# VectorE's differences one group later, and an eleventh split tile, in a recommender kernel on one core

## The chip, the cores and the metric

The kernel runs on one core of a Trainium2 chip. The metric is the device time of one execution in microseconds (us). TensorE (PE in the profile) multiplies matrices, VectorE (DVE) and ScalarE (ACT) work elementwise, GpSimd (POOL) and SyncE (SP) issue transfers here. Each engine works through its own list of instructions in order and waits on semaphores that others raise.

## What is computed

For each of 1024 samples, 39 embedding rows of 16 numbers are gathered from 39 tables. Two layers of a compressed interaction network follow, and then three dense layers:

```python
z0 = jnp.einsum('bid,bjd->bdij', x0, x0).reshape(B, D, F0 * F0)
cur0 = jax.nn.relu(jnp.einsum('bdk,kl->bld', z0, W0))
next_h, direct0 = jnp.split(cur0, 2, axis=1)
z1 = jnp.einsum('bid,bjd->bdij', x0, next_h).reshape(B, D, F0 * Fk)
cur1 = jax.nn.relu(jnp.einsum('bdk,kl->bld', z1, W1))
result = jnp.concatenate([direct0, cur1], axis=1)
z = jnp.sum(result, axis=-1)
...
h = jnp.concatenate([z, dense_ctx], axis=1)
h = jnp.maximum(h @ W_top1 + b_top1, 0.0)
h = jnp.maximum(h @ W_top2 + b_top2, 0.0)
y = h @ W_top3
```

Here F0 is 39, D is 16, and 64 of the 128 rows of the first layer (`next_h`) go into the second one.

## The kernel before, in words

The samples are cut into 32 units of 32 samples; with 16 numbers each that is 512 columns, one bank of PSUM. A round is four units, 128 samples, for which the dense layers run once.

**A unit's data.** GpSimd gathers the rows of a unit, ten indirect transfers (L149), up to four units ahead. SyncE (L206 to L241) stores them to memory, and loads them back in the layouts that the products need: `own`, `near` and `hop` for layer 0 (L175), `feat_rep` for layer 1 (L186). The hidden rows of layer 0 go to memory (L194) and come back replicated as `hid_rep` (L199). `feat_rep` and `hid_rep` have two buffers. SyncE's list is fixed: for each unit u it waits for the last plain product of unit u-1 before it loads `feat_rep` for u+1, then for the copies of `hid_rep`, then for the layer-0 products of u+2 before it loads the next `near`.

**Layer 0** of unit u+2 is worked on while layer 1 of unit u runs. VectorE makes its products in two instructions (`make_z0`, L334), TensorE multiplies seven tiles (`layer0`, L400), ScalarE applies relu (`relu0`, L252), VectorE sums over 16 columns (`sum0`, L371).

**Layer 1** of a unit is 20 tiles of 128 products by 512 columns, in four groups (t = 0 to 3) of five tiles. ScalarE first copies a row set of `hid_rep` to PSUM (`move_hidden`, L272, two buffers `hid_ps`). The tiles of a group are of two kinds. The plain tiles are multiplied as they are, in f32. The split tiles are taken apart into two parts in the format f32r: VectorE makes the product `zs` (`make_split`, L349), ScalarE rounds it to `z_hi` (`round_hi`, L265), VectorE makes the difference `z_lo` = `zs` - `z_hi` (`make_lo`, L363). The weights of these tiles lie ready in two parts as well, and TensorE makes three multiplications: `w_hi` by `z_hi`, `w_lo` by `z_hi`, `w_hi` by `z_lo` (`layer1`, L411). `SPLIT` says how many tiles of each group are split: 2, 3, 2 and 3, ten of twenty; the others are plain (`make_plain`, L356).

**The order on VectorE** (L383 to L396) is written out by hand. For each unit: the products of layer 0 for unit u+2; then for each group the split products, the plain products, the differences; the sum of the previous unit's layer 1 (`sum1`, L375) after group 1; the sum of layer 0 of unit u+2 at the end. A group's difference waits for ScalarE's rounding of the same group.

**The order on ScalarE** (L297 to L318), for each unit: copy 1, rounding 0, relu of the previous unit's layer 1, copy 2, rounding 1, relu of layer 0 of unit u+2, in three of four units a part of the dense layers, copy 3, rounding 2, copy 0 of the next unit, rounding 3. A copy waits until the plain products of two groups before are made, a rounding until TensorE is done with the group three before.

**The order on TensorE** (L466 to L476), for each unit: in three of four units a dense layer, layer 0 of unit u+2, then the four groups: plain tiles, the two products with `z_hi`, the product with `z_lo`.

Buffers: `zs` two, `zp`, `z_hi` and `z_lo` three each. `make_split` waits for the difference two groups before, `make_plain` until TensorE has used the plain products three groups before, `make_lo` until it has used the split ones three groups before.

Of the kernel before, what the change touches and what calls it, by code (L numbers as in the profile page):

```python
# [25 lines left out]

GI, SI = 8, 5
GJ, TJ = 16, 4
SPLIT = (2, 3, 2, 3)
PLAIN = tuple(SI - n for n in SPLIT)  # L30
SMAX, PMAX = max(SPLIT), max(PLAIN)
NSPLIT, NPLAIN = sum(SPLIT), sum(PLAIN)
S_AT = [sum(SPLIT[:t]) for t in range(TJ)]
P_AT = [sum(PLAIN[:t]) for t in range(TJ)]
# [7 lines left out]
def tower(nc, table, ids, id_base, w0_ij, w0_ji, w1_split, w1_plain, dense_t, w_top1, b_top1, w_top2, b_top2,  # L42
# [8 lines left out]
    with ExitStack() as ctx:  # L51
# [89 lines left out]
        @block.gpsimd  # L141
        def _(pool):
            pool.wait_ge(rows_made, 1)
            for u in range(UNITS):
                q = u % RU
                if u >= RU:
                    pool.wait_ge(x_stored[q], 16 * FB * (u // RU))
                for g in range(FG):
                    nc.gpsimd.indirect_dma_start(  # L149
                        emb[q][:, g, :], None, table,  # L150
                        bass.IndirectOffsetOnAxis(ids_sb[:, u * FG + g:u * FG + g + 1], 0)).then_inc(gathered[q], 16)
# [96 lines left out]
        def _(act):  # L248
# [16 lines left out]
            def round_hi(u, t):  # L265
                n = TJ * u + t
                act.wait_ge(zs_made, n + 1)
                if n >= HI_BUFS:
                    act.wait_ge(split_used, n - HI_BUFS + 1)
                nc.scalar.activation(z_hi[n % HI_BUFS][:, 0:SPLIT[t], :], zs[n % ZS_BUFS][:, 0:SPLIT[t], :], ACT.Copy).then_inc(hi_made, 1)  # L270

# [52 lines left out]
        @block.vector  # L324
        def _(dve):
            dve.wait_ge(ids_in, 32)
            nc.vector.tensor_tensor(ids_sb[:].rearrange("p (u g) -> p u g", g=FG), ids_sb[:].rearrange("p (u g) -> p u g", g=FG),
                                    base_sb[:].unsqueeze(1).broadcast_to([P, UNITS, FG]), ALU.add).then_inc(rows_made, 1)
            dve.wait_ge(w0_in, 32)
            nc.vector.tensor_tensor(w0_sb[:], w0_sb[:], w0_back, ALU.add).then_inc(w0_folded, 1)  # L330
            dve.wait_ge(w1_rounded, 1)
            nc.vector.tensor_tensor(w1_lo[:], w1_whole, w1_hi[:].bitcast(f32), ALU.subtract).then_inc(w1_parted, 1)

            def make_z0(u):  # L334
                dve.wait_ge(pair_in, 32 * (u + 1))
                if u:
                    dve.wait_ge(cur0_done, u)
                else:
                    dve.wait_ge(w0_folded, 1)
                nc.vector.tensor_tensor(z0[:, 0:NEAR, :], near[:],  # L340
                                        own[:].unsqueeze(1).broadcast_to([PAIR0, NEAR, U]), ALU.mult).then_inc(z0_made, 1)
                dve.wait_ge(hop_in, 16 * (u + 1))
                nc.vector.tensor_tensor(z0[:, NEAR:, :], near[:, 0:FAR, :],  # L343
                                        hop[:].unsqueeze(1).broadcast_to([PAIR0, FAR, U]), ALU.mult).then_inc(z0_made, 1)

            def hidden(u, t, n):
                return hid_ps[t % 2][:].unsqueeze(1).broadcast_to([P, n, U])

            def make_split(u, t):  # L349
                n = TJ * u + t  # L350
                if n >= ZS_BUFS:
                    dve.wait_ge(lo_made, n - ZS_BUFS + 1)
                nc.vector.tensor_tensor(zs[n % ZS_BUFS][:, 0:SPLIT[t], :], feat_rep[u % 2][:, 0:SPLIT[t], :],  # L353
                                        hidden(u, t, SPLIT[t]), ALU.mult).then_inc(zs_made, 1)

            def make_plain(u, t):  # L356
                n = TJ * u + t
                if n >= ZP_BUFS:
                    dve.wait_ge(zp_used, n - ZP_BUFS + 1)
                nc.vector.tensor_tensor(zp[n % ZP_BUFS][:, 0:PLAIN[t], :], feat_rep[u % 2][:, SPLIT[t]:, :],  # L360
                                        hidden(u, t, PLAIN[t]), ALU.mult).then_inc(zp_made, 1)

            def make_lo(u, t):  # L363
                n = TJ * u + t
                dve.wait_ge(hi_made, n + 1)
                if n >= LO_BUFS:
                    dve.wait_ge(split_used, n - LO_BUFS + 1)
                nc.vector.tensor_tensor(z_lo[n % LO_BUFS][:, 0:SPLIT[t], :], zs[n % ZS_BUFS][:, 0:SPLIT[t], :],  # L368
                                        z_hi[n % HI_BUFS][:, 0:SPLIT[t], :].bitcast(f32), ALU.subtract).then_inc(lo_made, 1)

            def sum0(u):  # L371
                dve.wait_ge(act0_done, u + 1)
                nc.vector.tensor_reduce(top0[0:HALF, u * S:(u + 1) * S], act0[u % 2][0:HALF, :].rearrange("p (s d) -> p s d", d=DIM), AX.X, ALU.add).then_inc(sum0_done, 1)  # L373

            def sum1(u):  # L375
                dve.wait_ge(act1_done, u + 1)
                nc.vector.tensor_reduce(top1[:, u * S:(u + 1) * S], act1[u % 2][:].rearrange("p (s d) -> p s d", d=DIM), AX.X, ALU.add).then_inc(sum1_done, 1)  # L377

            make_z0(0)
            make_z0(1)  # L380
            sum0(0)
            sum0(1)
            for u in range(UNITS):  # L383
                if u + 2 < UNITS:
                    make_z0(u + 2)
                dve.wait_ge(feat_in[u % 2], 16 * (u // 2 + 1))
                for t in range(TJ):
                    dve.wait_ge(hid_moved, TJ * u + t + 1)
                    make_split(u, t)
                    make_plain(u, t)  # L390
                    make_lo(u, t)
                    if u and t == 1:
                        sum1(u - 1)
                if u + 2 < UNITS:
                    sum0(u + 2)
            sum1(UNITS - 1)  # L396

        @block.tensor
# [138 lines left out]
```

## Time and profile before

| what | us |
|---|---|
| median of 3 runs | 817.58 |
| lowest and highest of them | 813.52 and 819.26 |
| the profiled execution, its own time | 816.54 |
| span of that execution, first to last instruction | 814.7 |
| VectorE busy in the span | 708.2 (87%) |
| TensorE busy in the span | 748.2 (92%) |
| ScalarE busy in the span | 281.2 (35%) |
| GpSimd busy in the span | 482.1 (59%) |

All times of the rows below are microseconds from the first instruction, unless marked ns. An operand reads out<-in with the program's names, buffer numbers left out, and L with a number is a line of the kernel. A matrix multiplication's end is modelled in the profile, its start is recorded. Exact f32 multiplications have two records a tile.

### The profile page before, as it was taken

To read this page: it belongs to the slowest core of one execution; us is meant where nothing else is said; L and a number is where in the kernel's file an instruction comes from. 1 tells how busy PE (TensorE), PEld (TensorE's weight loads), DVE (VectorE), ACT (ScalarE), POOL (GpSimd) and SP (SyncE) were. 2 spreads that over 40 slices of the span, in tenths; PEclk is the share of its full clock that TensorE was granted. 3 is DMA by queue.
4 is the path that set the end of the run, shared out by engine and by line. 5 is a ranking of instruction groups with operands and counts; after the bars stand their busy time and mean duration, and the time that the engine had idled before them with its cause. 6 is when DMAs were issued, how large, how long until landed. Compare 5 with 4: busy or idle time off the path is not lost.

```text
span 814.7 us, 6956 instructions
## 1 busy us (share of the span) xinstructions
PE 748.2 (92%) x2352; PEld 423.0 (52%) x2352; DVE 708.2 (87%) x515; ACT 281.2 (35%) x378; POOL 482.1 (59%) x324
## 2 busy tenths in 40 slices
PE   0643999999999999999999999999999999999987
PEld 0211555555655555555655555555655555555644
DVE  1122899999999999999999999999999999999993
ACT  1000343333343443334343443334343444334442
POOL 6777788888878676787676766876876400000000
PEclk9866999999999999999999999999999999999997
DMA  4656888877777778877777778887777777875500
GB/s 120 145 139 147 206 204 205 203 191 168 167 182 178 177 174 193 201 194 163 172 175 182 182 172 187 203 193 179 161 177 181 179 175 176 198 195 121 119 0 0
DMA packets 81351, 136.14 MB, mean 167 GB/s; under 512 B 52155, under 2 KB 58734, under 8 KB 69380
## 3 DMA queue, kind: packets, MB, share of 16 engines
q1 hardware_dynamic: 71076, 133.06, 67.4%
q0 software_dynamic: 10240, 2.64, 3.2%
q8 instruction: 18, 0.29, 0.2%
q14 instruction: 17, 0.14, 0.1%
HBM read 128.84 MB, written 8.20 MB: 168 GB/s over the span
## 4 chain that ended last, share of the span: by engine, by line
DVE 60%; issue 17%; ACT 12%; DMA 5%; POOL 2%; PE 2%; SPq 1%; DVEq 0%; ACTq 0%
DVE zs L353 22%; ACT z_hi L270 12%; DVE z_lo L368 9%; DVE zp L360 9%; DVE z L340 8%; DVE z L343 6%; DVE top L377 3%; DVE low L373 2%; POOL emb L149 2%; DMA emb<-table,ids_sb 1%; DMA x_dram<-emb 1%; DMA near<-x_dram 1%; DMA h_dram<-act 1%; PE cur L419 1%; DMA x_dram<-x_dram 1%
## 5 line engine op out<-in xcount | busy, mean ns | idle before, releaser
L149 POOL DMA_INDIRECT emb<-table,ids_sb x320 | 481.9, 1506 | 158.9 <-issue 91.7
L270 ACT ACTIVATE z_hi<-zs 128x1024 fp32r<-128x1024 f32 (+1 forms) x128 | 162.9, 1272 | 429.2 <-DVE zs L353 429.2
L419 PE MATMUL cur<-zp,w_sb 128*128 128x512 f32 x640 | 296.8, 594 | 2.6 <-DVE zp L360 2.6
L368 DVE TENSOR_TENSOR z_lo<-zs,z_hi 128x1024 fp32r<-128x1024 f32 (+1 forms) x128 | 190.4, 1487 | 28.6 <-ACT z_hi L270 28.6
L360 DVE TENSOR_TENSOR zp<-feat_rep,hid_ps 128x1536 f32<-128x1536 f32 (+1 forms) x128 | 188.9, 1476 | 0.0
L353 DVE TENSOR_TENSOR zs<-feat_rep,hid_ps 128x1024 f32<-128x1024 f32 (+1 forms) x128 | 188.8, 1475 | 0.0
L419 PEld LDWEIGHTS cur<-zp,w_sb 128*128 128x128 f32 x640 | 119.7, 189 | 120.8 <-issue 106.3
L424 PE MATMUL cur<-z_hi,w_hi 128*128 128x512 f32 x320 | 177.8, 555 | 0.0
L405 PE MATMUL cur<-z,w_sb 117*128 117x512 f32 x256 | 122.3, 622 | 36.3 <-DVE z L340 36.3
L425 PE MATMUL cur<-z_hi,w_lo 128*128 128x512 f32 x320 | 126.5, 395 | 0.0
L340 DVE TENSOR_TENSOR z<-near,own 117x2048 f32<-117x2048 f32 x32 | 72.8, 2275 | 44.9 <-DMA near<-x_dram 44.9
L405 PEld LDWEIGHTS cur<-z,w_sb 117*128 117x128 f32 x256 | 48.3, 199 | 93.4 <-issue 74.7
L428 PE MATMUL cur<-z_lo,w_hi 128*128 128x512 f32 x320 | 95.7, 396 | 0.0
L278 ACT ACTIVATE hid_ps<-hid_rep 128x512 f32<-128x512 f32 x128 | 76.4, 597 | 45.4 <-DVE zp L360 25.0
L408 PE MATMUL cur<-z,w_sb 117*128 117x512 f32 x192 | 87.6, 592 | 0.0
L424 PEld LDWEIGHTS cur<-z_hi,w_hi 128*128 128x128 f32 x320 | 60.5, 189 | 39.2 <-issue 27.5
L425 PEld LDWEIGHTS cur<-z_hi,w_lo 128*128 128x128 f32 x320 | 60.3, 189 | 39.1 <-issue 30.6
L428 PEld LDWEIGHTS cur<-z_lo,w_hi 128*128 128x128 f32 x320 | 60.2, 188 | 14.7
L408 PEld LDWEIGHTS cur<-z,w_sb 117*128 117x128 f32 x192 | 36.5, 190 | 45.9 <-issue 45.9
L343 DVE TENSOR_TENSOR z<-near,hop 117x1536 f32<-117x1536 f32 x32 | 55.8, 1744 | 0.0
L257 ACT ACTIVATE act<-cur 128x512 f32<-128x512 f32 x32 | 18.6, 581 | 34.0 <-PE cur L408 34.0
L462 PE MATMUL out_ps<-w_sb 117*128 117x512 f32 x16 | 9.7, 775 | 22.2 <-DMA x_dram<-emb 22.2
(24 smaller groups left out, 174.4 us busy)
## 6 DMA issues: line engine op xcount, KB each, us to landing
feat_rep<-x_dram SPq DMA_DIRECT2D x32, 1280.0 KB, 8.6
hid_rep<-h_dram SPq DMA_DIRECT2D x32, 1024.0 KB, 12.7
near<-x_dram SPq DMA_DIRECT2D x32, 936.0 KB
own<-x_dram SPq DMA_DIRECT2D x32, 234.0 KB
hop<-x_dram SPq DMA_DIRECT2D x32, 234.0 KB
emb<-table,ids_sb POOLq DMA_INDIRECT x320
h_dram<-act SPq DMA_DIRECT2D x32, 128.0 KB
x_dram<-emb SPq DMA_DIRECT2D x128, 20.0 KB
```

Of the source, the lines that this page charges most:

```text
L149: nc.gpsimd.indirect_dma_start(emb[q][:, g, :], None, table, bass.IndirectOffsetOnAxis(ids_sb[:, u * FG + g:u * FG + g + 1], 0)).then_inc( ...
L270: nc.scalar.activation(z_hi[n % HI_BUFS][:, 0:SPLIT[t], :], zs[n % ZS_BUFS][:, 0:SPLIT[t], :], ACT.Copy).then_inc(hi_made, 1)
L340: nc.vector.tensor_tensor(z0[:, 0:NEAR, :], near[:], own[:].unsqueeze(1).broadcast_to([PAIR0, NEAR, U]), ALU.mult).then_inc(z0_made, 1)
L353: nc.vector.tensor_tensor(zs[n % ZS_BUFS][:, 0:SPLIT[t], :], feat_rep[u % 2][:, 0:SPLIT[t], :], hidden(u, t, SPLIT[t]), ALU.mult).then_inc ...
L360: nc.vector.tensor_tensor(zp[n % ZP_BUFS][:, 0:PLAIN[t], :], feat_rep[u % 2][:, SPLIT[t]:, :], hidden(u, t, PLAIN[t]), ALU.mult).then_inc( ...
L368: nc.vector.tensor_tensor(z_lo[n % LO_BUFS][:, 0:SPLIT[t], :], zs[n % ZS_BUFS][:, 0:SPLIT[t], :], z_hi[n % HI_BUFS][:, 0:SPLIT[t], :].bitc ...
L405: nc.tensor.matmul(cur0[u % 2][:], w0_sb[:, t, :], z0[:, t, :], start=t == 0, stop=False)
L408: last = nc.tensor.matmul(cur0[u % 2][:], w0_sb[:, t, :], z0[:, t, :], start=False, stop=t == TILES0 - 1)
L419: last = nc.tensor.matmul(bank[:], w1_sb[:, P_AT[t] + s, :], zp[n % ZP_BUFS][:, s, :], start=t == 0 and s == 0, stop=False)
L424: nc.tensor.matmul(bank[:], w1_hi[:, S_AT[t] + s, :], z_hi[n % HI_BUFS][:, s, :], start=False, stop=False)
L425: nc.tensor.matmul(bank[:], w1_lo[:, S_AT[t] + s, :], z_hi[n % HI_BUFS][:, s, :], start=False, stop=False)
L428: last = nc.tensor.matmul(bank[:], w1_hi[:, S_AT[t] + s, :], z_lo[n % LO_BUFS][:, s, :], start=False, stop=t == TJ - 1 and s == SPLIT[t] - 1)
```

## The change

Two things are changed. In the loop over groups, VectorE makes a group's differences one group later: after the split products of the next group and ahead of its plain products. The differences of the last group of a unit come after the sum of layer 0, at the unit's end, and `sum1` moves from group 1 to group 2. And group 2 has three split tiles and two plain ones in place of two and three, so eleven of the twenty tiles are split; the weights are cut accordingly by the same constants. The lists of the other engines are the same, with the new counts.

```diff
-SPLIT = (2, 3, 2, 3)
+SPLIT = (2, 3, 3, 3)
...
                 for t in range(TJ):
                     dve.wait_ge(hid_moved, TJ * u + t + 1)
                     make_split(u, t)
+                    if t:
+                        make_lo(u, t - 1)
                     make_plain(u, t)
-                    make_lo(u, t)
-                    if u and t == 1:
+                    if u and t == 2:
                         sum1(u - 1)
                 if u + 2 < UNITS:
                     sum0(u + 2)
+                make_lo(u, TJ - 1)
             sum1(UNITS - 1)
```

## Rows read from the trace of the kernel before

**Rows 1.** The chain of work that ended last, by engine and by line.

```profile
DVE 60%; issue 17%; ACT 12%; DMA 5%; POOL 2%; PE 2%; SPq 1%; DVEq 0%; ACTq 0%
```

**Rows 2.** Waits: engine and line, waited for: us in total, times, longest.

```profile
DVE z L340 <- DMA near<-x_dram: 44.9, 3, 20.3
PE cur L405 <- DVE z L340: 36.3, 13, 13.4
...
DVE z_lo L368 <- ACT z_hi L270: 28.6, 64, 2.1
...
PEld cur L419 <- DVE zp L360: 6.4, 13, 1.9
```

**Rows 3.** Timeline of VectorE, unit 14: start, duration, instruction, [idle before].

```profile
401.54 1.20 DVE L353 TENSOR_TENSOR zs<-feat_rep,hid_ps 128x1024 f32<-128x1024 f32 x1
...
402.67 1.74 DVE L360 TENSOR_TENSOR zp<-feat_rep,hid_ps 128x1536 f32<-128x1536 f32 x1
...
404.33 1.21 DVE L368 TENSOR_TENSOR z_lo<-zs,z_hi 128x1024 fp32r<-128x1024 f32 x1
...
405.47 1.74 DVE L353 TENSOR_TENSOR zs<-feat_rep,hid_ps 128x1536 f32<-128x1536 f32 x1
...
407.13 1.20 DVE L360 TENSOR_TENSOR zp<-feat_rep,hid_ps 128x1024 f32<-128x1024 f32 x1
...
408.76 1.76 DVE L368 TENSOR_TENSOR z_lo<-zs,z_hi 128x1536 fp32r<-128x1536 f32 x1 [0.42 <-ACT z_hi L270]
...
410.43 0.68 DVE L377 TENSOR_REDUCE top<-act 128x32 f32<-128x512 f32 x1
...
411.03 1.21 DVE L353 TENSOR_TENSOR zs<-feat_rep,hid_ps 128x1024 f32<-128x1024 f32 x1
...
420.53 2.27 DVE L340 TENSOR_TENSOR z<-near,own 117x2048 f32<-117x2048 f32 x1
...
422.73 1.74 DVE L343 TENSOR_TENSOR z<-near,hop 117x1536 f32<-117x1536 f32 x1
...
424.39 1.21 DVE L353 TENSOR_TENSOR zs<-feat_rep,hid_ps 128x1024 f32<-128x1024 f32 x1
```

**Rows 4.** Units 14 to 17: us; busy of PE, PEld, DVE, ACT, POOL; clock; DMA.

```profile
401.54:492.97 91.43, 90.96 (x293) 51.98 (x292) 88.06 (x65) 34.78 (x47) 67.14 (x42) 1.00 0.78 181
```

**Rows 5.** Timeline of TensorE beside the same unit: start, duration to the last end.

```profile
399.80 1.61 PE L448 MATMUL out_ps<-h,wt_sb 128*128 128x128 f32 x13
...
401.25 3.60 PE L405 MATMUL cur<-z,w_sb 117*128 117x512 f32 x8
...
404.69 2.74 PE L408 MATMUL cur<-z,w_sb 117*128 117x512 f32 x6
...
407.26 2.74 PE L419 MATMUL cur<-zp,w_sb 128*128 128x512 f32 x6
...
410.77 0.62 PE L428 MATMUL cur<-z_lo,w_hi 128*128 128x512 f32 x2
...
411.24 1.88 PE L419 MATMUL cur<-zp,w_sb 128*128 128x512 f32 x4
```

**Rows 6.** Groups by line and shape on ScalarE: busy us, mean ns | idle before.

```profile
L270 ACT ACTIVATE z_hi<-zs 128x1536 fp32r<-128x1536 f32 x64 | 95.1, 1486 | 137.8 <-DVE zs L353 137.8
...
L278 ACT ACTIVATE hid_ps<-hid_rep 128x512 f32<-128x512 f32 x128 | 76.4, 597 | 45.4 <-DVE zp L360 25.0 <-DMA hid_rep<-h_dram 16.6
...
L270 ACT ACTIVATE z_hi<-zs 128x1024 fp32r<-128x1024 f32 x64 | 67.8, 1059 | 291.3 <-DVE zs L353 291.3
...
L257 ACT ACTIVATE act<-cur 128x512 f32<-128x512 f32 x32 | 18.6, 581 | 34.0 <-PE cur L408 34.0
...
L283 ACT ACTIVATE h<-top_ps,bt_sb 128x128 f32<-128x128 f32 x32 | 9.1, 373 | 3.1 <-PE top_ps L440 3.1
```

**Rows 7.** Timeline at the end of unit 0: copy on ScalarE, last difference on VectorE.

```profile
96.00 0.60 ACT L278 ACTIVATE hid_ps<-hid_rep 128x512 f32<-128x512 f32 x1 [4.53 <-DVE zp L360]
...
98.04 1.81 DVE L368 TENSOR_TENSOR z_lo<-zs,z_hi 128x1536 fp32r<-128x1536 f32 x1 [2.06 <-ACT z_hi L270]
```

## The prediction

> **What bounds the kernel now.** I read the chain of waits first. 60% of it is VectorE, and no line of TensorE has more than 1% [rows 1]: time follows the order in which VectorE makes its products. "Issue" (17%) and the ScalarE part (12%) lie between VectorE instructions, as the next views show. The waits come second. In the steady part VectorE has one kind only, 64 times: `make_lo`, 28.6 us in all, for ScalarE's rounding (L270) of the same group [rows 2]. Its three long waits for `near` belong to the start. TensorE in its turn waits for VectorE 13 times at layer 0 and 13 times at layer 1 [rows 2]: it has no backlog that would set the pace, but little to spare either.
>
> The third view is VectorE's own timeline over one unit (the reader should look at distances from start to start, not at durations) [rows 3]. From split product to split product it is 424.39 - 401.54 = 22.85 us. I call S the split products, P the plain ones, L the differences; "small" is two tiles (128x1024), "large" three (128x1536). Distances:
> - S small 1.13 (401.54 to 402.67), S large 1.66 (405.47 to 407.13)
> - P large 1.66 (402.67 to 404.33), P small 1.63 (407.13 to 408.76), of which 0.42 is the wait
> - L small 1.14 (404.33 to 405.47), L large 1.67 (408.76 to 410.43)
> - each sum 0.60, the layer-0 products 2.20 and 1.66.
>
> Two small and two large groups give 5.58 (S) + 6.58 (P) + 5.62 (L) + 1.20 + 3.86 = 22.84 us: the unit is nothing but VectorE's instructions and two stalls. The next start regularly lies about 0.07 us before the end of the instruction in front of it (402.67 against 401.54 + 1.20), except at the stall. A small P without a stall should therefore take 1.13, as a small S does, and one stall costs 1.63 - 1.13 = 0.50, not 0.42.
>
> Fourth, TensorE. Over four units (91.43 us, granted clock 1.00, its 2.4 GHz level) it was busy 90.96 [rows 4]; busy ends are modelled, so I count passes. An exact f32 tile is two passes (six stand for the three tiles of P0, from 407.26), (404.69 - 401.25)/8 = 0.43 us each; a split tile is three passes of (411.24 - 410.77)/2 = 0.235 us; a pass of the final layers (399.80 to 401.25, 13 of them) is 0.112 us [rows 5]. A unit has 34 exact passes (7 layer-0 tiles, 10 plain) and 30 split ones: 14.6 + 7.05 = 21.6 us. Four units and the round's 36 short passes: 86.5 + 4.0 = 90.6 of 91.4 us. TensorE is only 1% behind VectorE as a bound.
>
> **The change part by part.**
>
> *L one group later.* Today L(t) stands right behind P(t). After a three-tile S the small P gives ScalarE 1.2 us for a rounding of 1.49 us [rows 6], hence the stall, two a unit. With the change S(t+1) lies between as well. From the start of S(0), with the distances above, the new order is S0 0, P0 1.13, S1 2.79, L0 4.45, P1 5.59, S2 6.72, L1 8.38, P2 10.05, sum 11.18, S3 11.78, L2 13.44, P3 15.11, sum 16.24, L3 16.84, z 18.51 to 22.37. ScalarE's queue is copy(2), rounding 1, relu0 (and at times the final layers' outputs), copy(3), rounding 2, copy of the next unit, rounding 3. With 0.60 a copy, 0.58 a relu, four times 0.37 for the final layer, 1.06 a small rounding and 1.49 a large one [rows 6] the roundings end near 2.3, 6.0, 10.2 and 14.9 in the unit; the L's begin at 4.45, 8.38, 13.44 and 16.84. Every margin is 1.9 us or more, against the 0.4 us by which rounding was late. So both stalls go: -1.00 us a unit. What is late next is nothing on VectorE: copy(3) must be there at 11.78, and with TensorE no later than now it is there by 8.7 in the worst of four units (6.0 + 0.58 + 1.5 + 0.60). S(n) waits for L(n-2), which now has just one instruction between them, P(n-1) of at least 1.13 us; I cost that at nothing.
>
> *Eleven tiles split in place of ten.* Group 2 goes from two and three to three and two. S grows and P shrinks by the same 0.53; L goes from small to large, +0.53 us a unit. ScalarE gets +0.43, off the path. TensorE changes two exact passes for three split ones: 0.705 - 0.86 = -0.155 us.
>
> *The two together.* VectorE's unit: -1.00 + 0.53 = -0.47, so 22.38 us. Bounds: twelve of sixteen joints between VectorE instructions become ones that the trace does not have (S to L, L to P, P to S, P to sum, sum to L, L to z). All eight kinds that it does have overlap by about 0.07 to 0.08 us. From below I allow 0.02 more overlap each (another -0.2 a unit), from above none at all (+0.95 a unit, the slower rival below); I take the same overlap, since no kind in the trace lacks it.
>
> The Trainium skill speaks against this, in "VectorE: DVE Perf Modes", section "The DRAIN you can't avoid": after each VectorE operation the next does not start until the pipe has emptied, except where it is not held. The rows show starts before the end of the instruction in front, so the trace sides with the exception. By the bare rule a stall is worth its 0.42 only and the larger L 0.55, so -0.29 a unit and some 807 us; the sum here goes by the rows.
>
> *TensorE behind it.* Its unit is now 32 x 0.43 + 33 x 0.235 = 21.5 us; a round 85.9 + 4.0 = 89.9 us, against VectorE's 4 x 22.38 = 89.5. It trails by 0.4 us more each round, some 3 us over seven and a half rounds, on top of the 2.9 us by which it is behind in the unit shown (P0 ends at about 404.4, its first pass is at 407.26) [rows 3, 5]. What that could block: relu0 of two units on stands in ScalarE's queue before copy(3), and with 2.7 us of work from it to copy(3)'s end it must start by about 9.1 in the unit. TensorE's layer 0 ends as its first plain pass begins, at 2.8 plus the lag; a lag up to 6.2 us costs nothing, and I expect 5 to 6 at the worst unit. In the last two units TensorE has no layer 0 (14 x 0.43 = 6.0 us) while VectorE loses 3.86 and one 0.60 sum, so TensorE takes back 3.5 to 4 us and VectorE sets the end again.
>
> *Start, end, queues.* In unit 0 rounding 3 sits behind a copy that starts at 96.00, 4.5 us after the copy before could have let it go, as it needs the hidden rows of unit 1 from memory; L3 starts at 98.04 [rows 7]. That transfer does not depend on VectorE here, so unit 0 gains only the 0.60 sum that now lies ahead of L3. In unit 31 P3 ends at 16.3 in either order (sums of the same distances), and what follows is the same: nothing. SP waits for P3, z and the copies; P3 and z come at the same place in the unit, so each transfer has its lead within half a microsecond. POOL's gathers run ahead by several units and are not touched.
>
> Sum: 30 units x 0.47 = 14.1, plus 0.6: 14.7 us. The profiled execution took 816.5 us with a span of 814.7; after it 800.0 of span, 801.8 in all. The median of the runs is 1.0 us above that execution, so I predict **803 us**.
>
> **Rivals.**
>
> 1. *TensorE becomes the bound.* It is within 0.5% by the count. If it kept no idle time a round would be 89.9 us, 1.5 less than now: 7.5 rounds, 11 us, 806. If it also kept today's 0.8 us of waiting a round (new ones are possible: L2 ends 15.1 in the unit, 0.8 after its roundings' passes would, if TensorE had no lag), 90.7: 5 us, 812. For it: the 26 waits show a lag near zero once a round. Against it: a lag that grows 0.4 a round hides these waits, and the end takes it back.
>
> 2. *The stall stays in another form.* L waits for ScalarE as before at one group in the unit, because rounding is queued behind relu and copy, which wait for TensorE: 0.50 a unit, gain gone, 817. It decides from a lag of 6.2 us; then VectorE cannot be slower than TensorE's pace, so it hardly costs more. Against it: 1.9 us margins. That the reorder does nothing is the same case with the same price.
>
> 3. *Slower: the new joints lose their overlap.* Place: the twelve new joints of each unit. Price 0.08 each, 0.95 a unit; less the gain, +0.48 x 30 = +14: 832. It decides from six joints on (6 x 0.08 = 0.47). For it: none of the twelve is in the trace, and S now follows another product without a difference between. Against it: overlap is alike at products from PSUM, differences from SBUF and sums. The skill's rule named above would, taken bare, want this at every joint, old ones too.
>
> **How the numbers follow.** Forecast (both stalls gone, VectorE sets the pace; 799 to 806): 0.66. Rival 1 (805 to 812): 0.18. Rival 2 (about 817): 0.10. Rival 3: 0.04; the rest, 0.02, is more overlap than seen. The range 798 to 811 holds the forecast and nearly all of rival 1. About 1% (8 us) is what a measurement of this kernel can tell from no change. Faster by more than that (below 809.4): 0.66 + 0.14 + 0.02 = 0.82; within it: 0.04 + 0.09 = 0.13; slower: rival 3 and 0.01 of rival 2, 0.05.
>
> **What would show it right or wrong.** Right: `make_lo` has no wait for ScalarE but in unit 0, VectorE's unit is 22.4 us from S0 to S0, small P takes 1.13, TensorE's waits in the middle become fewer and its lag grows by about 0.4 us a round, and the chain is still VectorE. Wrong: units of 22.5 us and more with VectorE waiting for `cur0` or for roundings (rivals 1 and 2), distances that equal durations at the new joints (rival 3), or a chain that turns to TensorE's passes well before the last unit.

## The result and the profile after

The changed kernel took 801.58 us (median of four runs, 801.14 to 804.78), beside 816.15 us for the kernel before in the same comparison. The ratio is 0.9831, 95% interval 0.9808 to 0.9855: 1.7% faster. The forecast was 803, range 798 to 811. The profiled execution took 801.14 us with a span of 799.35; worked out were 801.8 and 800.0. Three of the four runs had a mean granted clock of 0.979 and spans of 799.4 to 800.1 us, the fourth 0.973 and 803.0.

The timeline of VectorE in the changed kernel, unit 14 (columns as in [rows 3]):

```profile
395.75 1.20 DVE L353 TENSOR_TENSOR zs<-feat_rep,hid_ps 128x1024 f32<-128x1024 f32 x1
396.88 1.73 DVE L360 TENSOR_TENSOR zp<-feat_rep,hid_ps 128x1536 f32<-128x1536 f32 x1
398.54 1.74 DVE L353 TENSOR_TENSOR zs<-feat_rep,hid_ps 128x1536 f32<-128x1536 f32 x1
400.21 1.21 DVE L368 TENSOR_TENSOR z_lo<-zs,z_hi 128x1024 fp32r<-128x1024 f32 x1
401.34 1.20 DVE L360 TENSOR_TENSOR zp<-feat_rep,hid_ps 128x1024 f32<-128x1024 f32 x1
402.47 1.73 DVE L353 TENSOR_TENSOR zs<-feat_rep,hid_ps 128x1536 f32<-128x1536 f32 x1
404.14 1.74 DVE L368 TENSOR_TENSOR z_lo<-zs,z_hi 128x1536 fp32r<-128x1536 f32 x1
405.81 1.20 DVE L360 TENSOR_TENSOR zp<-feat_rep,hid_ps 128x1024 f32<-128x1024 f32 x1
406.94 0.67 DVE L377 TENSOR_REDUCE top<-act 128x32 f32<-128x512 f32 x1
407.53 1.73 DVE L353 TENSOR_TENSOR zs<-feat_rep,hid_ps 128x1536 f32<-128x1536 f32 x1
...
412.00 0.67 DVE L373 TENSOR_REDUCE low<-act 64x32 f32<-64x512 f32 x1
412.59 1.74 DVE L368 TENSOR_TENSOR z_lo<-zs,z_hi 128x1536 fp32r<-128x1536 f32 x1
414.26 2.27 DVE L340 TENSOR_TENSOR z<-near,own 117x2048 f32<-117x2048 f32 x1
...
418.13 1.20 DVE L353 TENSOR_TENSOR zs<-feat_rep,hid_ps 128x1024 f32<-128x1024 f32 x1
```

No idle time stands in brackets any more. A small P takes 401.34 to 402.47, 1.13 us, where it took 1.63 with its stall [rows 3]; the large L takes 1.67 (404.14 to 405.81). Every start still lies 0.06 to 0.08 us before the end in front of it, at the new joints (S to L, L to P, P to S, P to sum, sum to L, L to z) too. From S to S the unit is 418.13 - 395.75 = 22.38 us, the number that was worked out; the starts within the unit, too, lie within 0.01 us of those worked out.

The waits of the changed kernel (engine and line, waited for: us in total, times, longest):

```profile
PE cur L407 <- DVE z L340: 33.7, 6, 15.0
...
PEld cur L421 <- DVE zp L360: 2.3, 7, 0.4
...
DVE z_lo L368 <- ACT z_hi L270: 2.0, 1, 2.0
```

`make_lo` waited 64 times, 28.6 us [rows 2]; now once, in unit 0. TensorE's waits for VectorE have halved in number. The busy times over units 14 to 17 (columns as in [rows 4]):

```profile
395.75:485.27 89.52, 89.52 (x295) 52.46 (x294) 89.52 (x66) 37.24 (x47) 77.33 (x41) 1.00 0.78 185
```

Before, VectorE was busy 88.06 of 91.43 us and TensorE 90.96 [rows 4]. Now both are busy all the time (matmul ends are modelled, so for TensorE this says only that the profile shows no gap). The chain of waits has changed sides:

```profile
PE 78%; DVE 7%; DMA 7%; issue 3%; POOL 2%; SPq 2%; ACT 0%; DVEq 0%
```

It had DVE 60% and PE 2% [rows 1]. In the changed kernel it follows TensorE's matmuls back to about 170 us and VectorE only ahead of that. Whether this makes TensorE the bound is the question of the experiments.

Where the 15.40 us of span went, by the first split product of units 1 and 31 (104.24 and 781.81 before, 104.80 and 768.15 after): up to unit 1 it lost 0.56, over thirty units it gained 14.22 (0.474 a unit), and from unit 31 to the end it gained 1.74.

### The profile page after: what moved, and what is told of

Same layout as the page of the kernel before. It is cut to its first block, busy times and chain, and to the rows that moved or that the text cites. A ratio compares the mean times of both kernels' runs of the same rounds, so it can differ in the third digit from the quotient of the medians.

```text
span 799.4 us, 7020 instructions
## 1 busy us (share of the span) xinstructions
PE 738.2 (92%) x2384; PEld 428.4 (54%) x2384; DVE 720.1 (90%) x515; ACT 299.9 (38%) x378; POOL 551.9 (69%) x324
## 4 chain that ended last, share of the span: by engine, by line
PE 78%; DVE 7%; DMA 7%; issue 3%; POOL 2%; SPq 2%; ACT 0%; DVEq 0%
PE cur L421 27%; PE cur L407 11%; PE cur L430 9%; PE cur L427 9%; PE cur L426 9%; PE cur L410 8%; POOL emb L149 2%; DVE zs L353 2%; DVE z_lo L368 2%; DMA near<-x_dram 2%; PE out_ps L450 2%; PE top_ps L442 2%; DMA x_dram<-emb 2%; DMA emb<-table,ids_sb 1%; DMA h_dram<-act 1%
## 5 line engine op out<-in xcount | busy, mean ns | idle before, releaser
L149 POOL DMA_INDIRECT emb<-table,ids_sb x320 | 551.7, 1724 | 100.7 <-issue 97.2
L270 ACT ACTIVATE z_hi<-zs 128x1536 fp32r<-128x1536 f32 (+1 forms) x128 | 176.7, 1380 | 302.4 <-DVE zs L353 302.1
L421 PE MATMUL cur<-zp,w_sb 128*128 128x512 f32 x576 | 268.6, 593 | 0.0
L368 DVE TENSOR_TENSOR z_lo<-zs,z_hi 128x1536 fp32r<-128x1536 f32 (+1 forms) x128 | 205.7, 1607 | 2.0 <-ACT z_hi L270 2.0
L353 DVE TENSOR_TENSOR zs<-feat_rep,hid_ps 128x1536 f32<-128x1536 f32 (+1 forms) x128 | 205.1, 1603 | 0.2 <-ACT hid_ps L278 0.2
L426 PE MATMUL cur<-z_hi,w_hi 128*128 128x512 f32 x352 | 190.2, 540 | 0.0
L360 DVE TENSOR_TENSOR zp<-feat_rep,hid_ps 128x1024 f32<-128x1024 f32 (+1 forms) x128 | 171.1, 1337 | 0.0
L421 PEld LDWEIGHTS cur<-zp,w_sb 128*128 128x128 f32 x576 | 108.6, 189 | 101.0 <-issue 90.5
L427 PE MATMUL cur<-z_hi,w_lo 128*128 128x512 f32 x352 | 139.3, 396 | 0.0
L430 PE MATMUL cur<-z_lo,w_hi 128*128 128x512 f32 x352 | 103.2, 396 | 0.0
```

Of the source, the lines that this page charges most:

```text
L149: nc.gpsimd.indirect_dma_start(emb[q][:, g, :], None, table, bass.IndirectOffsetOnAxis(ids_sb[:, u * FG + g:u * FG + g + 1], 0)).then_inc( ...
L421: last = nc.tensor.matmul(bank[:], w1_sb[:, P_AT[t] + s, :], zp[n % ZP_BUFS][:, s, :], start=t == 0 and s == 0, stop=False)
L426: nc.tensor.matmul(bank[:], w1_hi[:, S_AT[t] + s, :], z_hi[n % HI_BUFS][:, s, :], start=False, stop=False)
L427: nc.tensor.matmul(bank[:], w1_lo[:, S_AT[t] + s, :], z_hi[n % HI_BUFS][:, s, :], start=False, stop=False)
L430: last = nc.tensor.matmul(bank[:], w1_hi[:, S_AT[t] + s, :], z_lo[n % LO_BUFS][:, s, :], start=False, stop=t == TJ - 1 and s == SPLIT[t] - 1)
```

## The experiments

All are compared by their spans, which leave out the same 1.8 us, and by the ratio of their times to the kernel before. One caution: the first unit begins when a transfer lands, and S0 of unit 1 lay between 103.3 and 105.5 us in all these runs, whatever the change; up to 2 us of a span are that. Where a microsecond matters I count from S0 of unit 1 to the end.

**The parts alone.** The new order with ten split tiles:

```diff
-SPLIT = (2, 3, 3, 3)
+SPLIT = (2, 3, 2, 3)
```

> The new order alone, ten split tiles as before. My theory: VectorE's unit would be 22.38 - 0.54 = 21.84 us if it set the pace, but TensorE's round grows by four times 0.16 to 90.7 us, 22.67 a unit, and now sets it. Span some 802 us (799.4 of the changed kernel, plus 32 x 0.16 = 5.2, less about 3 that TensorE idles in its first units there), 804 in all; VectorE begins to wait for TensorE, by way of ScalarE. Rival, VectorE sets the pace in the changed kernel: 799.4 - 31 x 0.54 = 783 of span.

Measured: span 800.9, median 805.15 us, ratio 0.9877 (0.9841 to 0.9913). The busy row over units 14 to 17, VectorE's wait and ScalarE's queue ahead of it:

```profile
390.79:481.51 90.72, 90.72 (x293) 52.28 (x292) 87.65 (x65) 34.66 (x47) 76.70 (x47) 1.00 0.77 183
```

```profile
583.41 0.60 ACT L257 ACTIVATE act<-cur 128x512 f32<-128x512 f32 x1 [5.13 <-PE cur L410]
583.90 0.62 ACT L288 ACTIVATE h<-out_ps,bt_sb 128x128 f32<-128x128 f32 x2
584.40 0.61 ACT L278 ACTIVATE hid_ps<-hid_rep 128x512 f32<-128x512 f32 x1
...
585.05 1.76 DVE L353 TENSOR_TENSOR zs<-feat_rep,hid_ps 128x1536 f32<-128x1536 f32 x1 [0.95 <-ACT hid_ps L278]
```

A round lasts 90.72 us with TensorE busy throughout (90.7 expected) and VectorE busy 87.65. VectorE runs units of 21.84 us until TensorE is 7 to 8 us behind, and then waits along the path that the prediction named: S3 for copy 3, that copy for relu0, relu0 for TensorE's layer 0. So the new order alone brings most of the gain, and hands the bound to TensorE. What the eleventh tile adds is small: from S0 of unit 1 to the end it is 697.5 us here and 694.6 in the changed kernel, and the intervals of the two ratios (0.9841 to 0.9913, 0.9808 to 0.9855) overlap.

The eleventh tile alone, in the old order:

```diff
-SPLIT = (2, 3, 2, 3)
+SPLIT = (2, 3, 3, 3)
```

> The eleventh split tile alone, in the old order. My theory: group 2 gets a stall of 0.50 us like the other groups of three, and its difference grows by 0.54; a unit is 22.86 + 1.04 = 23.90 us on VectorE, span 814.7 + 32 x 1.04 = 848, 850 in all, with three waits of 0.42 for ScalarE's rounding in each unit. Rival, TensorE's count matters more than VectorE's: 32 x 0.16 = 5 us faster than before.

Measured: span 844.0, median 846.22 us, ratio 1.0379 (1.0338 to 1.0421). VectorE's unit is 23.90 us as expected, with a third stall:

```profile
568.93 1.22 DVE L360 TENSOR_TENSOR zp<-feat_rep,hid_ps 128x1024 f32<-128x1024 f32 x1
570.57 1.76 DVE L368 TENSOR_TENSOR z_lo<-zs,z_hi 128x1536 fp32r<-128x1536 f32 x1 [0.42 <-ACT z_hi L270]
```

The small P holds VectorE for 570.57 - 568.93 = 1.64 us where it takes 1.13 without the wait. Of the 4 us between 844 and 848 half is my count: thirty units bear the difference (31.1 us), not 32. The rest is an S0 of unit 1 that came 0.6 us earlier, and 1.3 us less from S0 of unit 31 to the end (TensorE's clock, last section). TensorE's 5 us less show nowhere in the units. The two parts are not additive: -13.8 us of span alone, +29.3 alone, -15.4 together.

**Which engine binds the changed kernel.** These three runs leave out work that the result needs; they only ask which engine sets the time. First less work for VectorE (the edit of `sum0`; `sum1` is cut in the same way):

```diff
-                nc.vector.tensor_reduce(top0[0:HALF, u * S:(u + 1) * S], act0[u % 2][0:HALF, :].rearrange("p (s d) -> p s d", d=DIM), AX.X, ALU.add).then_inc(sum0_done, 1)
+                nc.vector.tensor_reduce(top0[0:HALF, u * S:u * S + 2], act0[u % 2][0:HALF, 0:2 * DIM].rearrange("p (s d) -> p s d", d=DIM), AX.X, ALU.add).then_inc(sum0_done, 1)
```

> The changed kernel with less for VectorE and the same for TensorE: the two sums of a unit take 2 of its 32 samples each (the other sums are left out, their places are zeroed at the start). About 0.45 us less a sum, 0.9 a unit. My theory: both engines are within 1% of each other and TensorE is the one that ends last, so only the idle time of TensorE's first units goes, 3 to 4 us: span near 796. Rival, VectorE still sets the pace: 31 x 0.9 = 28 us less, 771.

Measured, over four units of that run (columns as in [rows 4]):

```profile
390.25:480.28 90.03, 90.03 (x297) 52.99 (x296) 85.76 (x66) 36.43 (x47) 66.24 (x40) 1.00 0.77 183
```

With VectorE relieved a round lasts 90.03 us: TensorE's own pace, 0.51 above VectorE's 89.52 in the changed kernel.

Then less for TensorE:

```diff
-                        nc.tensor.matmul(bank[:], w1_lo[:, S_AT[t] + s, :], z_hi[n % HI_BUFS][:, s, :], start=False, stop=False)
+                        if t < TJ - 1 or s:
+                            nc.tensor.matmul(bank[:], w1_lo[:, S_AT[t] + s, :], z_hi[n % HI_BUFS][:, s, :], start=False, stop=False)
```

> The changed kernel with less for TensorE and the same for VectorE: one of the eleven products of w_lo with z_hi is left out in each unit, 0.233 us. My theory: VectorE's unit of 22.38 us is then the bound again, TensorE's lag no longer grows (its round becomes 89.1 us against 89.5), and the end comes earlier by the 0.7 us that TensorE is late in the last unit, no more: span 798.7. Rival, TensorE is the bound for most of the run, as the chain of waits has it (78%): 27 x 0.233 = 6 us less, 793.

Then both edits together:

> Both engines relieved: sums of 2 of 32 samples each on VectorE and one product of w_lo with z_hi less a unit on TensorE (both left out as in the two runs before). My theory: with VectorE out of the way each TensorE pass counts, 32 x 0.233 = 7.5 us below the run with small sums alone: span 789. Rival, the gain of TensorE's part is as small as it was alone (0.4 us): 796.

| kernel | span | from S0 of unit 1 to the end | ratio to before, interval |
|---|---|---|---|
| changed kernel | 799.4 | 694.6 | 0.9831, 0.9808 to 0.9855 |
| less for VectorE | 796.6 | 691.8 | 0.9787, 0.9752 to 0.9822 |
| less for TensorE | 799.0 | 693.7 | 0.9828, 0.9778 to 0.9878 |
| both | 787.4 | 684.1 | 0.9693, 0.9665 to 0.9721 |

Relieving VectorE gives 2.8 us of span and TensorE 0.3, relieving both 11.9; from S0 of unit 1 it is 2.7, 0.8 and 10.5. The intervals of the first three overlap; only the last is clear of them. Against the run with small sums, TensorE's pass gives 9.1 us, of which 1.4 is an earlier start; 7.7 remain, 7.5 were expected. The two engines bind together. The chain of the run with less for TensorE shows how little its share says in such a tie:

```profile
PE 66%; DVE 15%; DMA 9%; issue 5%; SPq 2%; POOL 1%; ACT 0%; DVEq 0%
```

TensorE still has 66% of the chain there, although VectorE sets the time: units of 22.38 us as before, and the last one ends 0.78 us sooner after its S0 (30.42 against 31.20).

**One tile more.**

```diff
-SPLIT = (2, 3, 3, 3)
+SPLIT = (3, 3, 3, 3)
```

> The changed kernel with a twelfth split tile (three in every group). My theory: VectorE's unit becomes 22.38 + 0.54 = 22.92 us and it sets the pace alone; 31 units more of 0.54: span 799.4 + 16.7 = 816, 818 in all, about the time of the kernel before. TensorE waits in every unit. Rival, TensorE is the bound throughout: 32 x 0.16 = 5 us less, 794 of span.

Measured: span 820.7, median 822.31 us, ratio 1.0070 (1.0049 to 1.0091). VectorE's unit is 22.91 us as expected, but unit 26 is 4.4 us longer, most of what 816 falls short by. Its copy waits for a load, and L3 for the rounding behind it:

```profile
696.01 0.60 ACT L278 ACTIVATE hid_ps<-hid_rep 128x512 f32<-128x512 f32 x1 [9.07 <-DMA hid_rep<-h_dram]
...
698.05 1.76 DVE L368 TENSOR_TENSOR z_lo<-zs,z_hi 128x1536 fp32r<-128x1536 f32 x1 [4.17 <-ACT z_hi L270]
```

The waits of SyncE's queue from 600 to 700 us tell why the load was issued late: it stood behind a store that waited for gathers.

```profile
SPq L166 <- DMA emb<-table,ids_sb: 50.4, 3, 22.4
```

GpSimd's own timeline in that run:

```profile
415.76 2.25 POOL L149 DMA_INDIRECT emb<-table,ids_sb  x1 [0.30 <-issue]
418.31 6.96 POOL L149 DMA_INDIRECT emb<-table,ids_sb  x1 [0.30 <-issue]
```

A gather that takes 0.94 us elsewhere lasts until 425.27, 0.8 us after VectorE's run of L3 and two layer-0 products (418.84 to 424.44). Nine gathers fit into a unit that needs ten. The end of a gather group, some 37 us after the S0 of seven units earlier at first, came up to 93 us after it late in the run. The changed kernel already stood at this limit: in the four units above GpSimd was busy 77.33 us, and between its 41 instructions lay no more than the usual 0.30 us each, which fills the 89.52.

I then put the last difference ahead of `sum0`, with twelve and with eleven tiles, so that a sum stands between it and the layer-0 products again:

```diff
+                make_lo(u, TJ - 1)
                 if u + 2 < UNITS:
                     sum0(u + 2)
-                make_lo(u, TJ - 1)
```

> Twelve split tiles as in that run before, with the last difference of a unit ahead of sum0, so that a sum again stands between it and the two layer-0 products. There a gather beside difference, product, product took 6.96 us, GpSimd finished 9 gathers a unit where 10 are needed, fell from 40 to 88 us behind its place, and a load of hid_rep came 4.2 us late in unit 26 (span 820.7). My theory: with the sum between, GpSimd gets its ten gathers done in a unit, nothing comes late, VectorE's unit stays 22.92 us, span 816. Rival, the late load has another cause (memory traffic): 820 again.

> The changed kernel (eleven tiles) with the last difference ahead of sum0. My theory: the same time within 1 us (span 799.4), as GpSimd is not late there, only 33 us behind the place where it was 10 us before; it regains that place, near 10 us. Rival, GpSimd's slower gathers cost the changed kernel time already: 2 us or more faster.

Measured, twelve tiles: span 820.9, ratio 1.0104 (1.0071 to 1.0137); the gather took 6.96 us as before, nine a unit, and a load came late in unit 22. My remedy failed: a 0.6 us sum does not let the gather in. That late gathers delay the load is read from the waits; what would speed the gathers up stays open. Eleven tiles: span 800.0, ratio 0.9842 (0.9803 to 0.9880), the same time as expected, but the gathers ended 38 us after the S0 of seven units earlier, not 10.

**GpSimd for a part of the differences.** To relieve both engines in earnest, GpSimd makes the differences of one group in place of VectorE (its semaphore replaces VectorE's where that group is waited for), and twelve or fourteen tiles are split:

```diff
+            def last_lo(u):
+                n = TJ * u + TJ - 1
...
+                subtract(nc.gpsimd, n).then_inc(lo_pool, 1)
...
+                if u >= AHEAD:
+                    last_lo(u - AHEAD)
```

> GpSimd makes the differences of group 3, behind the gathers of five units on, and twelve tiles are split (three in each group). VectorE's unit: 22.38 + 0.54 - 1.67 = 21.25 us; TensorE's round falls by 0.64 from 90.0 to 89.4, 22.35 a unit. My theory: TensorE at its own pace from the start, as in the run with small sums (796.6), less 32 x 0.16 = 5: span 791. That holds if GpSimd takes under some 5 us for a difference of three tiles, beside 17.2 us of gathers in a unit; how long it takes no run shows yet. Rival, GpSimd is too slow or holds VectorE up: 800 or more.

> The same with fourteen split tiles (3, 3, 4, 4). VectorE's unit 21.25 + 0.53 = 21.8 us, TensorE's round 89.4 - 1.3 = 88.1, 22.0 a unit: both engines are near each other again. My theory: 791 - 32 x 0.32 = 781 of span. Rival, GpSimd's difference of four tiles and its gathers together pass 22 us a unit: 790 or more.

Measured: spans 811.8 and 875.8 where 791 and 781 were expected, ratios 0.9974 (0.9952 to 0.9996) and 1.0765 (1.0733 to 1.0796). GpSimd and VectorE with twelve tiles:

```profile
418.42 1.21 DVE L386 TENSOR_TENSOR zp<-feat_rep,hid_ps 128x1024 f32<-128x1024 f32 x1
418.48 3.48 POOL L152 TENSOR_TENSOR z_lo<-zs,z_hi 128x1536 fp32r<-128x1536 f32 x1 [2.97 <-issue]
419.55 0.67 DVE L398 TENSOR_REDUCE low<-act 64x32 f32<-64x512 f32 x1
...
420.15 3.96 DVE L366 TENSOR_TENSOR z<-near,own 117x2048 f32<-117x2048 f32 x1
```

GpSimd was fast enough, 3.48 us. But the layer-0 product, 2.27 us by itself [rows 3], ended 2.15 us after GpSimd's difference did (424.11 against 421.96): by these times it stood still until GpSimd was done. The plain product and the sum beside it kept their 1.21 and 0.67. VectorE's unit was 22.91 us, 1.7 above the 21.25 worked out, which is what that one product lost. With fourteen tiles it took 5.49 us and the unit 24.98. So I moved GpSimd's part to group 1, beside products with one operand in PSUM, with a third `zs` buffer:

```diff
-AHEAD = 5
+AHEAD, GP = 5, 1
-                n = TJ * u + TJ - 1
+                n = TJ * u + GP
```

> Twelve split tiles, GpSimd makes the differences of group 1 in place of group 3, and zs has three buffers. In the run with group 3 GpSimd's difference took 3.48 us and VectorE's first layer-0 product, with two operands in SBUF, grew from 2.27 to 3.95 us beside it. Here the difference can begin 6.1 us into the unit (rounding 1), and until some 12 us VectorE has products with one operand in PSUM and a sum. My theory, that only instructions with two SBUF operands are held up: VectorE's unit is near 21.3 us, TensorE sets the pace with 22.35, span 791. Rival, any VectorE instruction beside GpSimd's difference is held up: up to 3.5 us a unit, span above 810 again.

> The same with fourteen split tiles (3, 4, 4, 3). GpSimd took 4.57 us for a difference of four tiles, from 6.1 to some 10.7 us in the unit, still ahead of VectorE's next difference. VectorE's unit is near 21.8 us, TensorE's 22.35 - 0.32 = 22.0: span 791 - 10 = 781. Rival, GpSimd starts late behind its gathers and meets VectorE's next difference, or TensorE waits for it: 790 or more.

Measured: spans 840.1 and 857.4, again far from the 791 and 781 expected, ratios 1.0357 (1.0315 to 1.0399) and 1.0570 (1.0527 to 1.0613). With twelve tiles:

```profile
426.50 3.48 POOL L152 TENSOR_TENSOR z_lo<-zs,z_hi 128x1536 fp32r<-128x1536 f32 x1
...
426.79 4.83 DVE L152 TENSOR_TENSOR z_lo<-zs,z_hi 128x1536 fp32r<-128x1536 f32 x1
```

GpSimd came late behind its gathers and met VectorE's next difference, which lasted 4.83 us in place of 1.74: VectorE's unit became 24.3 us where it is 21.2 without that, and GpSimd's gathers and difference together fill those 24.3. With fourteen tiles VectorE also waited for copies, and TensorE for GpSimd's differences (40.4 us in nine waits from 200 to 700 us), as the rival had it. I found no complete version clearly faster than the changed kernel: ten, eleven and twelve split tiles give 800.9, 799.4 and 820.7 us of span in the new order.

## Why the prediction was right

**The stall.** Priced at 0.50 us instead of the 0.42 that the wait says, from starts instead of durations. Right: P small is 1.13 with the wait gone, 1.64 with it. The Trainium skill's rule in "VectorE: DVE Perf Modes", section "The DRAIN you can't avoid", taken bare, would have given some 807 us by the prediction's estimate; the trace (starts 0.06 to 0.08 us before the end in front) sides with the exception that the section names.

**Margins of 1.9 us for the roundings.** Right while TensorE is not far behind: one wait, in unit 0. The run with ten tiles showed the limit too. I put it at a lag of 6.2 us for the unit with the longest dense part. There, in such a unit and at 6.65 us, S3 began 0.08 us late; at 8.1, in a unit with a shorter dense part, VectorE waited 0.96. In the changed kernel the lag in units with the longest dense part grew to 5.9 us (unit 29), so the run ended just ahead of that limit.

**The eleventh tile**, +0.53 us on VectorE, -0.155 on TensorE. Right: 22.38 us a unit, and the difference between ten and eleven tiles on VectorE is 22.38 - 21.84 = 0.54.

**The new joints.** Right: same overlap. Rival 3 fell.

**TensorE's lag.** 0.4 us a round was expected; it is 0.5 (in the first groups of units 8 and 28 TensorE begins 2.5 and 5.0 us behind, five rounds apart). The count itself was rounded short: 32 x 0.43 + 33 x 0.235 is 21.515, so a round is 90.1, not 89.9, and 90.03 was measured with VectorE relieved.

**"VectorE sets the end again."** Wrong, small in price, and it did not follow from my own numbers: a lag of 5 to 6 us less the 3.5 to 4 that TensorE takes back leaves some 2 us. The sizes held: the lag in the first group was 5.88 us in unit 29 and 2.43 in unit 31, so 3.45 were taken back. TensorE began the last group 0.71 us late, where it was 0.21 before; the relu of the last unit starts 21.05 us after its S0, against 20.53. So the end is TensorE's, and the chain with it, back to 170 us: a sign that I had named for the prediction being wrong came true. It was a bad sign to choose. VectorE's units set the pace, 22.38 us each without a wait from unit 1 to unit 28, and a pass less for TensorE in each unit gained 0.3 us. Rival 1 was right that TensorE has no idle time left, not in the price: its 806 charged each round with TensorE's 90 us, but a TensorE that trails VectorE by up to 6 us and takes more than half of it back in the last units hardly costs its excess.

**Gathers "not touched".** Wrong, and by luck without a price here. In the kernel before, a gather group ended 10 to 12 us after the S0 of seven units earlier, from unit 13 on; in the changed kernel 33 us after it. A price shows only with the twelfth tile.

**Unit 0 and the end.** Two terms were missed and nearly cancel, which is luck. Unit 0 was to gain 0.6; up to unit 1 it lost 0.56, since VectorE began 0.7 us later, and the unit itself gained only 0.1, as the copy waited for `hid_rep`:

```profile
97.19 0.60 ACT L278 ACTIVATE hid_ps<-hid_rep 128x512 f32<-128x512 f32 x1 [6.25 <-DMA hid_rep<-h_dram]
...
99.23 1.76 DVE L368 TENSOR_TENSOR z_lo<-zs,z_hi 128x1536 fp32r<-128x1536 f32 x1 [1.95 <-ACT z_hi L270]
```

After unit 31 nothing was to change; 1.74 us went: +0.52 for TensorE's lateness, -2.26 in the dense layers of the last round (next section but one). Sum: +0.56 - 14.22 + 0.52 - 2.26 = -15.40; worked out were -14.7. The units alone, 14.22 against 14.1, are where the prediction held; of the end, 2.26 us are not shown to come from the change.

## What to carry to other kernels

Read what a stall costs from the distance between starts: the overlap of neighbours goes with it (0.50 for a wait of 0.42). When a change speeds up the bound engine, count the next one in passes before you name the gain: here the order alone would have stopped at TensorE, and one tile moved from one engine to the other made both end together. In such a tie the chain of waits names one engine with 78%, yet relieving it alone gave 0.3 us and relieving both 11.9. And look at the engines off the path: the change left GpSimd no slack, and the next tile ran into that.

## What the runs showed of the hardware

**TensorE's clock at the end.** The 16 short passes of the second dense layer in the last round took 3.78 us before (from 807.28) and 2.05 after (from 794.03), which is 1.73 of the 2.26 us above. The granted clock of these stretches, before:

```profile
806.00:811.20 5.20, 3.83 (x17) 3.49 (x16) 0.00 (x0) 1.25 (x5) 0.00 (x0) 0.50 0.00 0
```

and after:

```profile
792.80:796.20 3.40, 2.05 (x16) 1.86 (x16) 0.00 (x0) 1.23 (x5) 0.00 (x0) 1.00 0.00 0
```

That is the 1.2 GHz level before and 2.4 GHz after. TensorE idled 1.61 and 1.23 us ahead of these passes before, 1.61 and 1.24 after. Before, it had also waited 1.44 us at 794.24 in the last unit, but that alone does not decide: the eleventh tile in the old order has the same wait (1.45 us at 824.80) and kept 1.00. With twelve tiles the clock there was 0.50 again; with twelve tiles and the last difference ahead of the sum, after the same idle times of 1.6 and 1.23 us, it was 1.00. What tips it is open.

**GpSimd and VectorE hold each other up.** A GpSimd difference of 3.48 us held up a VectorE instruction with two operands in SBUF until it was done (2.27 us became 3.96, 1.74 became 4.83), and left sums (0.67) and products with one operand in PSUM (1.21) alone. The Trainium skill states this in "SBUF — State Buffer", section "SBUF: two separate sides": an exclusive lock between GpSimd and a VectorE instruction with two SBUF inputs, held for the whole instruction by whichever starts first. The runs agree where GpSimd started first. The other way round a gather issue of 0.94 us grew to 6.96 beside a run of such VectorE instructions. That it is the same lock is not shown, nor why a sum of 0.6 us in the run is not enough for a gather to get in. It is the new order more than the tile that costs GpSimd time, as it puts L3 directly ahead of the two layer-0 products: the longest issue is 4.2 us before and with the eleventh tile alone, 7.0 with the order alone. The mean issue is 1506 ns before, 1540 with the tile alone, 1601 with the order alone, 1724 with both, and 1909 with twelve tiles.
